# Moving two of the last four tile transposes from TensorE to the DMA queue in a fused AdaLN + quantised FFN kernel

## The chip, the cores and the metric

One core of one Trainium2 chip runs the whole kernel. The metric is the device time of one execution in microseconds (us), lower is better. Engines are named as in the profile: PE (TensorE, matmuls and transposes), PEld (its weight loads), DVE (VectorE), ACT (ScalarE), POOL (GpSimd) and SP (the engine whose queue issues nearly all DMAs; its rows are marked SPq).

## The reference

Cut to what is computed here (B = 2, S = 1024, D = 256, H = 1024; every quantity in fp32):

```
U = (cond @ W_dec + b_dec).reshape(B, 257, 30);  param = einsum('bik,kj->bij', U, V)
y = einsum('bsd,bde->bse', x, param[:, :-1]) + param[:, -1]        # per-batch linear map
quant_act(a)    = round(a * 127 / max|a| over a row), clipped, / the same scale
quant_weight(w) = round(w / mean|w|) clipped to -1..1, * mean|w|
h   = gelu(quant_act(y) @ quant_weight(w1).T)
out = x + quant_act(h) @ quant_weight(w2).T
```

## The kernel before, in words

The 2048 rows of x are 16 tiles of 128 rows. A tile n goes through: y (low rank, through z), the quantisation of y, a transpose of quantised y, the first product with w1 (`product_1`, L437, into `ps_h[n % 2]`), GELU with scale on ACT (L578, into `h_tile(n)`), the row maximum on DVE, 1/scale on DVE, the quantisation of h to whole numbers in fp16 on POOL (`quantise_h`, L347, into `hq_h[n % 4]`), a transpose of that 128x1024 tile into `hq_t[n % 6]`, the second product with w2 (`product_2`, L457, eight matmuls of 256 columns into `ps_o` for even and `ps_z` for odd tiles), and the output on DVE (`output`, L722: product times scale plus x), stored in pairs of tiles from SP (`store`, L266).

Up to the end of the first products the tiles go through in pairs; `pair_h_maximum` (L679) and `pair_scales` serve two tiles at once for tiles 0 to 13, tiles 14 and 15 have their own maximum (L698) and scales (L703, L706). Tile 15 is quantised in halves, the first by DVE (L778), the second by POOL (L364).

There are two ways for the transpose of quantised h. In the first, SP issues one DMA that transposes (`transpose_hq` of the sync block, L259): it waits for `hq_ready`, and `product_2` waits for its landing (`hqt_landed`). Tiles 0 to 11 go this way. In the second, PE transposes eight 128x128 blocks against an identity, in two halves of four (`transpose_hq` of the tensor block, L474), into PSUM, and ACT (L620) or DVE (`copy_late`, L729) copies each half to `hq_t`; `product_2` waits for `late_copied`. Tiles 12 to 15 (`LATE = NT - 4` and up) go this way. The six half copies of tiles 12, 13, of 14's first and of 15's second half are ACT's; 14's second and 15's first half are DVE's.

The order on each engine is written out by hand, and each engine takes its instructions in that order:

- PE, at the end (L531 to L545): product_2 of tiles 8 and 9, then transposes 12, product 10, transposes 13, product 11, transposes 14, product 12, transposes 15, product 13, product 14, product 15. `product_2(n)` waits for `out_ready >= n - 1` (L451), that is for the output of tile n - 2, which reads the same PSUM bank.
- DVE, at the end (L759 to L785): output 8, maximum and scales of 14, output 9, maximum and scales of 15, its half of the quantisation of 15 (L778), output 10, output 11, `copy_late(14, 1)`, `copy_late(15, 0)`, then outputs 12, 13, 14, 15.
- SP (L281 to L293): for each pair p the transposes of tiles 2p and 2p+1 (and of a y pair for p = 1 to 3), then from p = 3 on the store of tiles 2p-6 and 2p-5; at p = 6 there is no transpose, only the store of tiles 6 and 7. The stores of 8 and 9, 10 and 11, 12 and 13, 14, and 15 follow.
- POOL: the quantisation of tiles in order, which waits before tile n for the landing of the transpose of tile n - 4 (L345).

Of the kernel before, what the change touches and what calls it, by code (L numbers as in the profile page):

```python
# [26 lines left out]
def adaln_ffn(nc, x, x_tr, small, w_dec, w1_tr, w2_tr, out):  # L27
# [4 lines left out]
    NT = B * TPB  # L32
# [14 lines left out]
    LAG = 6  # L47

    PAIRS, AHEAD = 7, 3
# [2 lines left out]

    LATE_Y = NP - 1

    LATE = NT - 4

    x_v = x.rearrange("b (p t) c -> p b t c", t=TPB)
    out_v = out.rearrange("b (p t) c -> p b t c", t=TPB)
# [2 lines left out]
    with ctx:  # L61
# [3 lines left out]
        def pb(name, shape, dt=FP32):  # L65
            return ctx.enter_context(nc.psum_tensor(name, shape, dt))

        def sem(name):
            return ctx.enter_context(nc.semaphore(name))
# [59 lines left out]
        ps_h = [pb(f"ps_h{k}", [P, 2, 512]) for k in range(2)]  # L129
        ps_y = pb("ps_y", [P, 2, 512])  # L130
# [3 lines left out]
        def blocks(bank, n):  # L134
            return bank[:, 0:n * P // 2].bitcast(FP16).rearrange("p (c q) -> p c q", c=n)
# [14 lines left out]

        y_max = [y_of[p][:, :, D] for p in range(AHEAD)]

        late_bank = {LATE: ps_y, LATE + 1: ps_h[0], LATE + 2: ps_y, LATE + 3: ps_h[1]}
        ps_hqt = {n: [blocks(late_bank[n][:, half, :], HC // 2) for half in range(2)] for n in late_bank}
        o_of = [(ps_o, ps_z)[n % 2][:, 0:D] for n in range(NT)]

# [44 lines left out]
        gelu_done = sem("gelu_done")  # L201
# [12 lines left out]
        late_hqt = sem("late_hqt_half_done")  # L214
        late_copied = {n: [sem(f"late_hqt{n}_copied{half}") for half in range(2)] for n in range(LATE, NT)}
        last_hq = [sem(f"last_hq_ready{n}") for n in range(2)]
        store_done = [sem(f"store_done{k}") for k in range(NO)]

        def place(n):

            return n // TPB, n % TPB
# [14 lines left out]
        @block.sync  # L236
        def _(sp):
            def load_wdec(n):
                sp.dma_start(w_dec_all[:, starts[n]:starts[n + 1]], w_dec[:, starts[n]:starts[n + 1]]).then_inc(s_wdec[n], 16)  # L239

            def load_xt(n0, n1, done):
                sp.dma_start(x_t[:, n0:n1, :, :], x_tr[:, n0:n1, :, :]).then_inc(done, 16)  # L242

            def load_w2(n):
                part = slice(n * HC // 2, (n + 1) * HC // 2)
                sp.dma_start(w2_sb[:, part, :], w2_tr[:, part, :]).then_inc(s_w2[n], 16)

            def load_x(b, t0, t1, done):
                sp.dma_start(x_sb[:, b, t0:t1, :], x_v[:, b, t0:t1, :]).then_inc(done, 16)

            def transpose_yq(p):
                sp.wait_ge(yq_ready, 2 * p + 2)
                sp.dma_start_transpose(yq_t[:, p, :, :, :].rearrange("p t c q -> p (t c) q"), yq_flat[p % 2]).then_inc(yqt_landed[p % 2], 16)

            def transpose_hq(n):
                sp.wait_ge(hq_ready, n + 1)
                if n >= LAG:
                    sp.wait_ge(mm2_done, n - LAG + 1)
                sp.dma_start_transpose(hq_t[n % LAG][:, :, :], hq_h[n % NB][:, :]).then_inc(hqt_landed[n % LAG], 16)  # L259

            def store(n0, n1):

                b, t = place(n0)
                p, i = n0 // 2, n0 % 2
                sp.wait_ge(out_ready, n1)
                sp.dma_start(out_v[:, b, t:t + n1 - n0, :], o_sb[p % NO][:, i:i + n1 - n0, :]).then_inc(store_done[p % NO], 16)  # L266

            for a in range(DC):
                sp.dma_start(w1_sb[:, a, :], w1_tr[:, a, :]).then_inc(s_w1[a], 16)  # L269
            for n in range(LOADS):  # L270
                load_wdec(n)
            load_xt(0, 2, s_xt[0])
            load_xt(2, 4, s_xt[1])
            load_w2(0)
            load_xt(4, 8, s_xt[2])
            load_w2(1)
            load_xt(8, NT, s_xt[3])
            for b in range(B):
                load_x(b, 0, TPB, s_x[b])

            for p in range(PAIRS):  # L281
                if 2 * p < LATE:
                    transpose_hq(2 * p)
                if 1 <= p < LATE_Y - AHEAD:
                    transpose_yq(p + AHEAD)
                if 2 * p < LATE:
                    transpose_hq(2 * p + 1)
                if p >= LAG // 2:
                    store(2 * p - LAG, 2 * p - LAG + 2)
            for n in range(SINGLE - LAG, NT - 2, 2):  # L290
                store(n, n + 2)
            store(NT - 2, NT - 1)
            store(NT - 1, NT)  # L293
            for k in range(NO):
                sp.wait_ge(store_done[k], 16 * (NP // NO + (1 if k == (NP - 1) % NO else 0)))
# [73 lines left out]
        def _(pe):  # L369
# [32 lines left out]
            def product_y(p):  # L402

                pe.wait_ge(z_copied, p // 2 + 1)
                if p >= 2:
                    pe.wait_ge(yq_ready, 2 * p if p > 2 else 2)
                for i in range(2):
                    r = 32 * (2 * (p % 2) + i)
                    last = nc.tensor.matmul(y_of[p][:, i, 0:D], z_t[p // 2][r:r + K, :], v_sb[r:r + K, :], start=True, stop=True)  # L409
                last.then_inc(y_done, 1)  # L410

            def transpose_yq(n):
                p, i0, i1 = YQT_PARTS[n]
                pe.wait_ge(yq_ready, 2 * p + i1)
                if n > 0:
                    pe.wait_ge(yqt_copied, n)
                for c in range(DC * i0, DC * i1):
                    last = nc.tensor.transpose(ps_yqt[n][:, c - DC * i0, :], yq_flat[p % 2][:, c * P:(c + 1) * P], ident_f[:, :])
                last.then_inc(yqt_done, 1)
# [22 lines left out]
            def product_2(n):  # L442
                k = n % LAG
                if n == 0:
                    pe.wait_ge(yqt_copied, EARLY_YQT)
                    for part in range(2):
                        pe.wait_ge(s_w2q[part], 1)
                if n == 1:
                    pe.wait_ge(z_copied, NQD)
                if n >= 2:  # L450
                    pe.wait_ge(out_ready, n - 1)  # L451
                if n < LATE:
                    pe.wait_ge(hqt_landed[k], 16 * (n // LAG + 1))
                for t in range(HC):
                    if n >= LATE and t % (HC // 2) == 0:
                        pe.wait_ge(late_copied[n][t // (HC // 2)], 1)
                    last = nc.tensor.matmul(o_of[n], hq_t[k][:, t, :], w2_t[:, t, :], start=(t == 0), stop=(t == HC - 1))  # L457
                last.then_inc(mm2_done, 1)

            def transpose_hq(n, half):  # L460

                if n < NT - 1:
                    pe.wait_ge(hq_ready, n + 1)
                else:
                    pe.wait_ge(last_hq[half], 1)
                if n == LATE:
                    pe.wait_ge(yqt_copied, len(YQT_PARTS))
                elif n == LATE + 2:
                    pe.wait_ge(late_copied[LATE][half], 1)
                else:  # L470
                    pe.wait_ge(gelu_done, NT - 1 if n == LATE + 1 else NT)
                for t in range(HC // 2):
                    c = half * HC // 2 + t
                    last = nc.tensor.transpose(ps_hqt[n][half][:, t, :], hq_h[n % NB][:, c * P:(c + 1) * P], ident_f[:, :])  # L474
                last.then_inc(late_hqt, 1)
# [55 lines left out]
            for p in range(LAG // 2, NP):  # L531
                product_1(2 * p)
                if p + 2 < NP:
                    product_y(p + 2)
                product_1(2 * p + 1)
                if p == LATE_Y - 1:
                    transpose_yq(EARLY_YQT)
                product_2(2 * p - LAG)
                product_2(2 * p - LAG + 1)
            for n in range(LATE, NT):  # L540
                for half in range(2):
                    transpose_hq(n, half)
                product_2(n - 2)
            product_2(NT - 2)
            product_2(NT - 1)  # L545

        @block.scalar
        def _(act):
# [63 lines left out]
            for n in range(2 * NP - 4, NT):  # L612
                gelu(n)
                if n == 2 * LATE_Y - 1:
                    copy_yqt(EARLY_YQT)
            for n, half in ((LATE, 0), (LATE, 1), (LATE + 1, 0), (LATE + 1, 1), (LATE + 2, 0), (LATE + 3, 1)):
                act.wait_ge(late_hqt, 2 * (n - LATE) + half + 1)
                act.wait_ge(mm2_done, n - LAG + 1)
                part = slice(half * HC // 2, (half + 1) * HC // 2)
                nc.scalar.activation(hq_t[n % LAG][:, part, :].bitcast(I16), ps_hqt[n][half].bitcast(I16),  # L620
                                     ACT.Copy).then_inc(late_copied[n][half], 1)
# [210 lines left out]
```

## Time and profile before

| | us |
|---|---|
| median of 2 timed runs | 68.68 (68.15 and 69.2) |
| the profiled execution | 67.9 |
| its span, first to last instruction | 65.9 |
| last product_2 matmuls start / last output on DVE starts | 61.94 / 63.01 |

Times below are from the start of the span. A line of the timeline gives start, duration of the merged group, engine, source line, operation, output <- input, and how many instructions were merged; in brackets the idle time of the engine ahead of it and what ended it.

### The profile page before, as it was taken

The page shows a single profiled execution, that of the slowest core. Times are in us where ns is not written, and L with a number is a line of the kernel's source. Part 1 is how long each engine was busy: PE and PEld are TensorE (multiplying, and loading weights), DVE is VectorE, ACT ScalarE, POOL GpSimd, SP SyncE. Part 2 cuts the span into 40 slices and gives each one's busy share as a digit, 9 for nine tenths or more (in the row PEclk, how much of TensorE's full clock was granted, in tenths as well). Part 3 has the DMA queues.
Part 4 walks back from the last instruction along what each step waited for, and adds up shares of the span by engine and source line. Part 5 has one row for each costly group of instructions (what it writes and reads, how often), then busy time and mean ns, then how long its engine had stood idle before and what let it go on. Part 6 is the DMA issues. An engine that isn't in the chain of part 4 may idle for free.

```text
span 65.9 us, 1276 instructions
## 1 busy us (share of the span) xinstructions
PE 56.4 (86%) x445; PEld 29.8 (45%) x445; DVE 44.7 (68%) x92; ACT 35.3 (54%) x51; POOL 25.5 (39%) x42
## 2 busy tenths in 40 slices
PE   2998699998898697999978959999999998969920
PEld 0324123221333253544514823754848486959800
DVE  2000707475626868998999898599897989996530
ACT  3505103900035879989986736757959392853000
POOL 6300000000000112988969391590685929960000
PEclk9999999999999999999999999999999999999999
DMA  0899999999999999900979969789699999624062
GB/s 0 172 379 418 423 415 414 414 400 392 409 410 440 398 428 428 393 40 0 82 17 227 189 122 193 135 168 196 123 270 184 266 195 293 235 76 159 0 239 80
DMA packets 18341, 16.17 MB, mean 246 GB/s; under 512 B 14752, under 2 KB 15136, under 8 KB 17952
## 3 DMA queue, kind: packets, MB, share of 16 engines
q1 hardware_dynamic: 18192, 15.86, 78.8%
q10 hardware_dynamic: 144, 0.24, 1.9%
q8 instruction: 3, 0.05, 0.3%
q14 instruction: 2, 0.02, 0.1%
HBM read 10.47 MB, written 2.10 MB: 191 GB/s over the span
## 4 chain that ended last, share of the span: by engine, by line
PE 38%; DMA 23%; DVE 15%; SPq 10%; POOL 4%; issue 3%; ACT 2%; DVEq 0%
DMA x_t<-in_x_tr_dram 19%; PE ps_h L437 16%; PE ps_o L457 8%; PE ps_z L457 7%; SPq L239 6%; DMA yq_t<-y_q 4%; PE ps_y L409 4%; DVE pair_max L679 3%; DVE h_max L698 3%; POOL hq_h L347 3%; DVE o_sb L722 3%; ACT w_dec_all L578 2%; SPq L242 1%; SPq L269 1%; DVE ps_y L661 1%
## 5 line engine op out<-in xcount | busy, mean ns | idle before, releaser
L347 POOL TENSOR_SCALAR hq_h<-w_dec_all,pair_rcp 128x1024 f16<-128x1024 f32 x14 | 15.7, 1121 | 9.2 <-DVE pair_rcp L694 9.2
L437 PE MATMUL ps_h<-w_t,yq_t 128*128 128x512 f16 x64 | 16.0, 380 | 1.7 <-DVE yq_t L674 1.0
L679 DVE TENSOR_REDUCE pair_max<-w_dec_all 128x2 f32<-128x2048 f32 (+1 forms) x8 | 16.1, 2012 | 0.3 <-ACT w_dec_all L578 0.2
L578 ACT ACTIVATE w_dec_all<-ps_h,pair_c 128x1024 f32<-128x1024 f32 x10 | 10.9, 1113 | 6.1 <-PE ps_h L437 6.1
L372 PE MATMUL ps_h<-warm_h 128*128 128x512 bf16 x35 | 11.5, 446 | 1.3 <-POOL warm_h L299 1.3
L437 PEld LDWEIGHTS ps_h<-w_t,yq_t 128*128 128x128 f16 x64 | 5.4, 97 | 9.0 <-issue 2.3
L313 POOL TENSOR_TENSOR c<-y_inv,s 128x2 f32<-128x2 f32 x3 | 0.6, 195 | 22.6 <-DVE y_inv L666 22.6
L457 PE MATMUL ps_o<-w_t,hq_t 128*128 128x256 f16 x64 | 8.3, 273 | 0.5 <-DVE o_sb L722 0.5
L457 PE MATMUL ps_z<-w_t,hq_t 128*128 128x256 f16 x64 | 8.3, 273 | 0.0
L550 ACT ACTIVATE w_abs<-w_sb 128x1024 f32<-128x1024 f32 x3 | 3.2, 1053 | 9.2 <-DMA w_sb<-in_w_tr_dram 9.2
L457 PEld LDWEIGHTS ps_o<-w_t,hq_t 128*128 128x128 f16 x64 | 6.0, 98 | 2.3 <-DVE o_sb L722 0.7
L578 ACT ACTIVATE w_dec_all<-ps_h,c 128x1024 f32<-128x1024 f32 x6 | 6.7, 1121 | 0.2 <-PE ps_h L437 0.2
L457 PEld LDWEIGHTS ps_z<-w_t,hq_t 128*128 128x128 f16 x64 | 6.2, 98 | 0.7
L372 PEld LDWEIGHTS ps_h<-warm_h 128*128 128x128 bf16 x35 | 3.3, 116 | 7.0 <-issue 4.9
L409 PE MATMUL ps_y<-small_sb,z_t 30*128 30x256 f32 x28 | 4.9, 425 | 0.9 <-ACT y_q L567 0.8
L626 DVE TENSOR_REDUCE w_sum<-w_sb 128x1 f32<-128x1024 f32 x1 | 1.2, 1221 | 5.5 <-DMA w_sb<-in_w_tr_dram 5.5
L722 DVE SCALAR_TENSOR_TENSOR o_sb<-ps_o,pair_c,x_sb 128x256 f32<-128x256 f32 x7 | 3.4, 482 | 1.6 <-PE ps_o L457 1.5
L554 ACT ACTIVATE w_r<-w_sb,s_rcp 128x1024 int16<-128x1024 f32 x2 | 2.2, 1142 | 4.0 <-DVE s_rcp L636 4.0
L567 ACT ACTIVATE y_q<-ps_y,pair_rcp 128x256 f16<-128x256 f32 x10 | 4.2, 471 | 0.2 <-DVE pair_rcp L694 0.2
L397 PE MATMUL ps_z<-x_t,u_sb 128*30 128x128 f32 x64 | 3.2, 280 | 0.5 <-DMA x_t<-in_x_tr_dram 0.5
L684 DVE TENSOR_REDUCE pair_max<-ps_y 128x2 f32<-128x512 f32 x5 | 3.4, 683 | 0.2 <-PE ps_y L409 0.2
L722 DVE SCALAR_TENSOR_TENSOR o_sb<-ps_z,pair_c,x_sb 128x256 f32<-128x256 f32 x7 | 3.3, 478 | 0.3 <-PE ps_z L457 0.3
(74 smaller groups left out, 61.3 us busy)
## 6 DMA issues: line engine op xcount, KB each, us to landing
w_sb<-in_w_tr_dram SPq DMA_DIRECT2D x4, 512.0 KB, 8.9
x_sb<-in_x_dram SPq DMA_DIRECT2D x2, 1024.0 KB, 18.8
out_dram<-o_sb SPq DMA_DIRECT2D x7, 256.0 KB, 2.8
w_dec_all<-in_w_dec_dram SPq DMA_DIRECT2D x3, 512.0 KB, 7.7
w_dec_all<-in_w_dec_dram SPq DMA_DIRECT2D x3, 448.0 KB, 8.4
x_t<-in_x_tr_dram SPq DMA_DIRECT2D x1, 1024.0 KB, 16.4
w_dec_all<-in_w_dec_dram SPq DMA_DIRECT2D x1, 576.0 KB, 10.4
x_t<-in_x_tr_dram SPq DMA_DIRECT2D x2, 256.0 KB, 11.2
```

What stands on the lines that cost most here:

```text
L239: sp.dma_start(w_dec_all[:, starts[n]:starts[n + 1]], w_dec[:, starts[n]:starts[n + 1]]).then_inc(s_wdec[n], 16)
L347: pool.tensor_scalar(hq_h[n % NB][:, :], h_tile(n), scale, 1.0, ALU.mult, ALU.mult).then_inc(hq_ready, 1)
L372: nc.tensor.matmul(ps_idle, warm_h[:, 0:P], warm_h[:, :], start=True, stop=True)
L397: last = nc.tensor.matmul(ps_z[32 * i:32 * i + K, 0:P], u_sb[:, a, :, place(n)[0]], x_t[:, n, a, :], start=(a == 0), stop=(a == DC - 1))
L409: last = nc.tensor.matmul(y_of[p][:, i, 0:D], z_t[p // 2][r:r + K, :], v_sb[r:r + K, :], start=True, stop=True)
L437: last = nc.tensor.matmul(ps_h[k][:, half, :], yq_t[:, p, n % 2, c, :], w1_t[:, c, half * HALF:(half + 1) * HALF], start=(c == 0), stop=(c ...
L457: last = nc.tensor.matmul(o_of[n], hq_t[k][:, t, :], w2_t[:, t, :], start=(t == 0), stop=(t == HC - 1))
L567: nc.scalar.activation(y_q[p % 2][:, i, :], y_of[p][:, i, 0:D], ACT.Copy, scale=scale).then_inc(yq_ready, 1)
L578: nc.scalar.activation(h_tile(n), ps_h[n % 2][:, :, :].rearrange("p a n -> p (a n)"), ACT.Gelu, scale=c1_of(n)).then_inc(gelu_done, 1)
L679: nc.vector.tensor_reduce(pair_max[:, p, 2 + i0:2 + i1], h_pair[p % NH][:, i0:i1, :], AXX, ALU.max, apply_absolute_value=True).then_inc(pa ...
L684: nc.vector.tensor_reduce(pair_max[:, p, 0:2], ps_y[:, :, 0:D], AXX, ALU.max, apply_absolute_value=True).then_inc(pair_max_ready, 1)
L722: nc.vector.scalar_tensor_tensor(o_sb[p % NO][:, i, :], o_of[n], c2_of(n), x_sb[:, b, t, :], ALU.mult, ALU.add).then_inc(out_ready, 1)
```

## The change

Tiles 12 and 13 take the first way: SP issues two more transposing DMAs. `LATE` becomes NT - 2, so the transposes on PE and the copies are left for tiles 14 and 15 only; tile 14's banks are `ps_y`, tile 15's `ps_h[0]`. The copies on ACT are then 14's first and 15's second half; DVE's code is untouched. In SP's order the store of tiles 6 and 7 stands ahead of the transpose of tile 12. PE's order at the end becomes: products 8, 9, 10, 11, 12, transposes 14, product 13, transposes 15, product 14, product 15.

```diff
-    LATE = NT - 4
+    LATE = NT - 2
...
-        late_bank = {LATE: ps_y, LATE + 1: ps_h[0], LATE + 2: ps_y, LATE + 3: ps_h[1]}
+        late_bank = {LATE: ps_y, LATE + 1: ps_h[0]}
...
             for p in range(PAIRS):
-                if 2 * p < LATE:
-                    transpose_hq(2 * p)
+                if p == PAIRS - 1:
+                    store(2 * p - LAG, 2 * p - LAG + 2)
+                transpose_hq(2 * p)
                 if 1 <= p < LATE_Y - AHEAD:
                     transpose_yq(p + AHEAD)
-                if 2 * p < LATE:
-                    transpose_hq(2 * p + 1)
-                if p >= LAG // 2:
+                transpose_hq(2 * p + 1)
+                if LAG // 2 <= p < PAIRS - 1:
                     store(2 * p - LAG, 2 * p - LAG + 2)
...
                 if n == LATE:
                     pe.wait_ge(yqt_copied, len(YQT_PARTS))
-                elif n == LATE + 2:
-                    pe.wait_ge(late_copied[LATE][half], 1)
                 else:
-                    pe.wait_ge(gelu_done, NT - 1 if n == LATE + 1 else NT)
+                    pe.wait_ge(gelu_done, NT - 1)
...
+            for n in range(NT - LAG, LATE - 1):
+                product_2(n)
             for n in range(LATE, NT):
                 for half in range(2):
                     transpose_hq(n, half)
-                product_2(n - 2)
-            product_2(NT - 2)
+                product_2(n - 1)
             product_2(NT - 1)
...
-            for n, half in ((LATE, 0), (LATE, 1), (LATE + 1, 0), (LATE + 1, 1), (LATE + 2, 0), (LATE + 3, 1)):
+            for n, half in ((LATE, 0), (LATE + 1, 1)):
```

## Rows read from the trace of the kernel before

**Rows 1.** The page: busy time by engine, and the granted clock by slice.
```profile
PE 56.4 (86%) x445; PEld 29.8 (45%) x445; DVE 44.7 (68%) x92; ACT 35.3 (54%) x51; POOL 25.5 (39%) x42
...
PEclk9999999999999999999999999999999999999999
```

**Rows 2.** The chain that ended last, from 53 us: start, length, what.
```profile
53.98 0.48 DVE o_sb L722
...
56.38 1.14 DVE h_max L698
...
58.33 0.49 DVE o_sb L722
...
63.01 0.48 DVE o_sb L722
```

**Rows 3.** Timeline of PE, 55 to 63 us.
```profile
55.08 0.62 PE L474 MATMUL ps_y<-ident_f,hq_h 128*128 128x128 f16 x8 [0.27 <-POOL hq_h L347]
...
57.73 0.61 PE L474 MATMUL ps_y<-ident_f,hq_h 128*128 128x128 f16 x8
58.86 1.05 PE L457 MATMUL ps_o<-w_t,hq_t 128*128 128x256 f16 x8 [0.52 <-DVE o_sb L722]
59.75 0.61 PE L474 MATMUL ps_h<-ident_f,hq_h 128*128 128x128 f16 x8
60.19 1.04 PE L457 MATMUL ps_z<-w_t,hq_t 128*128 128x256 f16 x8
61.07 1.04 PE L457 MATMUL ps_o<-w_t,hq_t 128*128 128x256 f16 x8
61.94 1.04 PE L457 MATMUL ps_z<-w_t,hq_t 128*128 128x256 f16 x8
```

**Rows 4.** Timeline of DVE and ACT, 58 to 61 us.
```profile
58.15 0.60 ACT L620 ACTIVATE hq_t<-ps_y 128x512 int16<-128x512 int16 x1 [0.23 <-PE ps_y L474]
...
58.72 0.48 DVE L722 SCALAR_TENSOR_TENSOR o_sb<-ps_z,pair_c,x_sb 128x256 f32<-128x256 f32 x1
...
60.17 0.43 DVE L729 COPY hq_t<-ps_h 128x512 int16<-128x512 int16 x1 [0.64 <-PE ps_h L474]
...
60.51 0.47 DVE L722 SCALAR_TENSOR_TENSOR o_sb<-ps_o,pair_c,x_sb 128x256 f32<-128x256 f32 x1
```

**Rows 5.** Timeline of POOL and of SP's queue, 47 to 64 us.
```profile
47.12 0.58 SPq L266 DMA_DIRECT2D out_dram<-o_sb  x1
...
51.35 2.65 SPq L259 DMA_TRANSPOSE hq_t<-hq_h  x2
...
53.90 1.12 POOL L347 TENSOR_SCALAR hq_h<-w_dec_all,pair_rcp 128x1024 f16<-128x1024 f32 x1 [1.32 <-DVE pair_rcp L694]
...
54.05 9.81 SPq L266 DMA_DIRECT2D out_dram<-o_sb  x7
...
55.16 1.12 POOL L347 TENSOR_SCALAR hq_h<-w_dec_all,pair_rcp 128x1024 f16<-128x1024 f32 x1
```

**Rows 6.** One line's instructions, L259: all, then those of 47.5 to 48.2 us.
```profile
L259 SPq DMA_TRANSPOSE hq_t<-hq_h x12: 1252/1290/2480, 31.1 to 52.7; - x12
...
DMA to landing us min/median/max: 3.2/3.4/4.5
```
```profile
L259 SPq DMA_TRANSPOSE hq_t<-hq_h x1: 1287/1287/1287, 47.9 to 47.9; - x1
...
DMA to landing us min/median/max: 3.6/3.6/3.6
```

**Rows 7.** One line's instructions, L266 (stores), those that touch 54.6 to 55 us.
```profile
L266 SPq DMA_DIRECT2D out_dram<-o_sb x2: 436/503/570, 54.0 to 54.7; - x2
...
DMA to landing us min/median/max: 2.7/2.7/2.8
```

**Rows 8.** Timeline of PE, 1 to 8 us: the first matmuls of 512 columns.
```profile
1.31 4.02 PE L372 MATMUL ps_h<-warm_h 128*128 128x512 bf16 x9 [1.31 <-POOL warm_h L299]
...
5.97 1.67 PE L372 MATMUL ps_h<-warm_h 128*128 128x512 bf16 x7
```

## The prediction

> **What bounds the kernel now.** I read the page first, then the chain of waits for the last 12 us, then the timeline of PE, DVE and SP over the same stretch, and last the landing times of single DMAs. By the page PE is busy for 86% of the span [rows 1], which invites the thought that 16 transposes fewer must help. But an average says nothing of the tail, and everything that the diff touches lies behind 54 us. There the chain [rows 2] is not PE's. It goes through DVE: output 8 at 53.98, maximum of 14, output 9, maximum of 15 at 56.38, its scales and half quantisation, output 10 at 58.33, and only then PE: product 12 starts at 58.86, after PE sat idle for 0.52 us for exactly that output [rows 3]. From 58.86 to 63.01 PE works without a gap and is the bound: product 12, transposes 15, product 13, product 14, product 15, each at the moment when PE comes free [rows 3]. Then come the last output at 63.01, its store, and the end.
>
> So there are two stretches. Before 58.86 PE has slack and DVE decides; after 58.86 PE decides. What matters is on which side of 58.86 an instruction of PE stands before and after the change.
>
> **What is removed from PE, ACT and the banks.** Transposes 12 and 13 are 16 PE instructions. Eight of them take 0.44 us of PE's time (59.75 to the next product at 60.19 [rows 3]), so 0.9 us go. Both stood at 55 to 57 us, ahead of the idle 0.52 us, in the stretch where DVE decides. Product 12 waits for output 10, output 10 stands behind the maximum of 15 on DVE, and none of these waits for transposes 12 or 13. I cost the removal at nothing; what covers it is DVE's own work from 53.98 to 58.82. Four copies on ACT, about 0.60 us each [rows 4], go too; ACT has nothing else to do there, and nothing but products 12 and 13 waited for them, so also nothing. Bounds for all of this: 0 to 0.9 us gained, 0.9 only if PE were the bound before 58.86; the 0.52 us of idle time speak for the lower end, which I take.
>
> **What is added to SP's queue and the DMA rings.** SP ends issuing the transpose of tile 11 at 54.00 (51.35 + 2.65), stores tiles 4 and 5 from 54.05, and tiles 6 and 7 from 54.65 for 0.44 us, as before [rows 5, 7]; the store moved ahead of transpose 12 therefore costs transpose 12 nothing much, since tile 12 is quantised only at 53.90 + 1.12 = 55.02 [rows 5] and SP is free at 55.1. It issues 12 at 55.1 and 13, quantised at 56.28, at 56.4 (one issue takes 1.25 to 1.3 us [rows 6]). The store of 8 and 9 moves from 56.4 to 57.7; nobody waits for it before the end, and the later stores start at 59.2 at the earliest, so SP is free again. POOL waits for nothing new: tiles 14 and 15 wait for the landings of 10 and 11 in both kernels.
>
> Twelve transposes landed 3.2 to 4.5 us after their issue, half of them by 3.4 [rows 6]. The one nearest to ours is tile 8's, issued right behind a store (47.12 [rows 5]): 3.6 us [rows 6]. Tile 12 has two stores right ahead. It lands at 58.3 to 58.7, by 4.5 at 59.6; I take 58.7. Product 12 can't start before 58.86 anyhow, so the slack is only 0.1 to 0.2 us, but it is there. Tile 13 lands at 56.4 + 3.3 to 3.6 = 59.7 to 60.0, by 4.5 at 60.9; product 13 comes at 60.2 (below). Cost taken: nothing, bounds 0 to 0.8 us.
>
> The Trainium skill (DMA: Bandwidth & Descriptors, section "Queues, rings and completion order") says that each DMA engine consumes its descriptors in the order of the ring. By it tile 12's data can't move before those of the two stores, which land at 57.4 [rows 7]; tile 8's 3.6 against 3.2 without a store ahead agrees with that. By the rule the late landing is a case to count with; without it the 3.2 of a free ring would hold and the slack would be 0.5 us. The sum is the same by both, only that rival's chance differs.
>
> **What is moved on PE, the part that costs.** Transposes 14 stood at 57.73, in front of product 12, and were done while PE would have waited for output 10 anyhow [rows 3]. Now they stand behind product 12. Products 10, 11 and 12 have no transposes left to fill PE while DVE works: product 11 waits for output 9 and product 12 for output 10, so PE idles longer, and 12 still starts at 58.86. Then:
>
> - product 12 at 58.86; PE free at 59.75 (as before [rows 3]).
> - transposes 14 at 59.75 to 60.19: the 0.44 us that had been hidden.
> - product 13 at 60.19 (output 11, DVE at 58.72, was over at 59.20 [rows 4]); PE free at 61.07 (60.19 to 61.07 took one product before [rows 3]).
> - transposes 15 at 61.07. Before, they stood ahead of product 13; the new order puts them behind it.
>
> **What this does to DVE.** DVE's order holds `copy_late(14, 1)` and `copy_late(15, 0)` ahead of output 12. Before, transposes 15 began at 59.75, the copy at 60.17, output 12 at 60.51 [rows 3, 4]: 0.42 and 0.34 us. In the new kernel the copy of 14 goes at 60.4 to 60.8, then DVE stands in front of the copy of 15, and output 12, whose product is done at 59.9, stands behind it. Transposes 15 at 61.07 give the copy at 61.49 and output 12 at 61.83. Product 14 shares the bank with product 12 and waits for output 12: an output started at 58.33 let PE start at 58.86, 0.53 us later [rows 2, 3]. So product 14 starts at 61.83 + 0.53 = 62.36, not at 61.52 when PE is free: a new idle time of 0.84 us. Product 15 follows 0.87 later at 63.23 (61.07 to 61.94 before), and its output 1.07 after that (61.94 to 63.01 [rows 2, 3]), at 64.30.
>
> **The sum.** 64.30 - 63.01 = 1.29 us later: 0.44 for transposes 14 and 0.84 for DVE held in front of the copy of 15, nothing off for the rest. Behind the last output nothing changes (one output, one store, its landing). The span goes from 65.9 to 67.2, the profiled execution's 67.9 to 69.2. That execution was the fastest of the three shown (67.9, 68.15, 69.2; the median of the two timed ones is 68.68). I take their mean, 68.4, as the kernel's usual time, and so 69.7 for the new one: 1.9% slower.
>
> **Rivals.** *Late landing (slower, 70.2).* Products 12 and 13 wait for their DMAs. Everything behind moves one for one with the larger lateness: at 4.5 us tile 12 comes at 59.6, that is 0.75 too late, at 4.0 about 0.25; I take 0.5, hence 70.2. For it: two stores ahead where tile 8 had one, and a slack of under 0.2 us. Against: the median of the twelve is 3.4, and tile 8's with a store right ahead took 3.6 [rows 6]. It decides from a landing 3.75 us after issue on.
>
> *DVE is not held (same, 68.8).* If output 12 got in ahead of the copy of 15, only 0.44 is added. Against it is the plain order of DVE's code and the idle 0.64 us in front of the same copy before, while output 12's product (58.86 + 1.05 [rows 3]) was done 0.3 us ahead of that copy [rows 4].
>
> *PE's saved time comes off the end (not slower, 67.2).* The place is the start of product 12. If it could start when PE is free rather than at output 10, the removed and moved transposes count. PE is free of product 9 at about 54.7; products 10, 11 and 12 back to back would put 12 at 54.7 + 2 x 0.87 = 56.4, and with the 5.44 us that I count from its start to the last output (58.86 to 64.30) that output starts at 61.9, 1.2 us before the old 63.01. It decides where 12 starts before 63.01 - 5.44 = 57.57. Against it: tile 12's landing would have to come within 2.5 us of its issue, where the fastest of twelve took 3.2 [rows 6], and DVE's chain up to output 10 would have to be over 1.3 us earlier.
>
> *The clock falls (slower, 72 or more).* PE idles more between 54.7 and 58.86: it does three sets of transposes less. The clock was granted in full in every slice before [rows 1]. At the start nine matmuls of 512 columns took 4.02 us, later seven took 1.67 [rows 8]: at 1.2 GHz a piece takes about twice as long as at 2.4 GHz. From 58.86 PE has four products and two sets of transposes, 4 x 0.87 + 0.88 = 4.4 us, so up to 4.4 us more. Against it: products 10 and 11 still lie in that stretch. 11 comes when output 9 is over, as the maximum of 15 starts (56.38 [rows 2]), so the longest gap is 58.86 - 56.4 - 0.87, about 1.6 us.
> The Trainium skill (TensorE: Matmul & The Clock Gate, Part 4) says that transposes don't count as activity of PE in the way matmuls do. By that rule the ones that leave this stretch had held up nothing, and this rival is weaker; no row before shows it by itself.
>
> **How the numbers follow.** A measurement of this kernel can tell about 2%, 1.4 us, from no change, and the forecast of 1.29 lies just under it. Forecast as worked out, 1.0 to 1.6 us: 0.72, of which 0.42 within 2% and 0.30 over it. Late landing: 0.14 (0.12 over 2%). DVE not held: 0.07, within. Clock: 0.03, over. PE's time off the end: 0.04, of which 0.03 faster by over 2%. Together faster 0.03, within 2% 0.52, slower 0.45 (0.30 + 0.12 + 0.03). The range: low end 1.0 us over a 67.8 run, 68.8; high end 1.3 + 0.4 over a 69.2 run, about 71.0. Outside are the faster case, the clock and the ends of the scatter.
>
> **What would show it in the new profile.** PE with 16 instructions fewer, ACT with 4, SP with 14 transposes of h. Product 12 at 58.9, held by DVE's output, with idle gaps ahead of products 11 and 12 that sum to about 2.4 us. Transposes 14 right behind product 12, transposes 15 behind product 13, DVE idle in front of its last copy, and a wait of product 14 for DVE of 0.8 us. Last output at 64.3. Tile 12's landing under 3.75 us. The prediction is wrong if product 12 starts elsewhere than at 58.9, if product 14 follows transposes 15 without a gap, or if PEclk falls.

## The result, and the profile after

| | us |
|---|---|
| kernel before | 68.87 median of 10 (67.81 to 70.88) |
| changed kernel | 70.86 median of 11 (69.3 to 71.26) |
| ratio | 1.0193, interval 1.0123 to 1.0263 |
| profiled execution of the changed kernel / its span | 71.39 / 69.3 |

The changed kernel's times fall into two groups, 69.3 to 69.9 (five) and 70.86 to 71.26 (six). A ratio, here and below, compares only those executions of each kernel that lie within 1.5% of its own fastest, with the kernel before timed again beside each experiment; so the ratio above is made from the lower group, while the median and the profiled execution belong to the upper one. Two things have to be explained: 1.3 us between the kernel before (five executions, 67.81 to 68.71) and the lower group, and another 1.5 us up to the upper group. The kernel before scatters as well: four of its ten executions took 69.03 to 69.41 and one took 70.88, so a part of the distance to the upper group need not be the change's.

The page of the changed kernel, busy time by engine: 16 instructions of PE and 4 of ACT are gone, as announced.

```profile
PE 55.6 (80%) x429; PEld 28.7 (41%) x429; DVE 44.6 (64%) x92; ACT 32.9 (47%) x47; POOL 25.5 (37%) x42
```

The end of its timeline, PE (start, length, engine, line, operation; in brackets the idle time ahead and what ended it):

```profile
56.93 1.03 PE L457 MATMUL ps_o<-w_t,hq_t 128*128 128x256 f16 x8 [1.56 <-DVE o_sb L721]
...
61.01 1.03 PE L457 MATMUL ps_o<-w_t,hq_t 128*128 128x256 f16 x8 [1.89 <-DMA hq_t<-hq_h]
...
61.88 0.61 PE L472 MATMUL ps_y<-ident_f,hq_h 128*128 128x128 f16 x8
...
62.33 1.04 PE L457 MATMUL ps_z<-w_t,hq_t 128*128 128x256 f16 x8
...
63.20 0.61 PE L472 MATMUL ps_h<-ident_f,hq_h 128*128 128x128 f16 x8
...
64.50 1.05 PE L457 MATMUL ps_o<-w_t,hq_t 128*128 128x256 f16 x8 [0.69 <-DVE o_sb L721]
...
65.38 1.04 PE L457 MATMUL ps_z<-w_t,hq_t 128*128 128x256 f16 x8
```

and DVE over the same stretch:

```profile
54.53 0.48 DVE L721 SCALAR_TENSOR_TENSOR o_sb<-ps_o,pair_c,x_sb 128x256 f32<-128x256 f32 x1 [0.17 <-PE ps_o L457]
...
58.88 0.48 DVE L721 SCALAR_TENSOR_TENSOR o_sb<-ps_o,pair_c,x_sb 128x256 f32<-128x256 f32 x1
...
63.63 0.42 DVE L728 COPY hq_t<-ps_h 128x512 int16<-128x512 int16 x1 [0.67 <-PE ps_h L472]
...
63.97 0.47 DVE L721 SCALAR_TENSOR_TENSOR o_sb<-ps_o,pair_c,x_sb 128x256 f32<-128x256 f32 x1
...
66.46 0.48 DVE L721 SCALAR_TENSOR_TENSOR o_sb<-ps_z,c,x_sb 128x256 f32<-128x256 f32 x1 [0.39 <-PE ps_z L457]
```

The last output starts at 66.46 instead of 63.01 [rows 2], 3.45 us later. Three pieces make it up. Output 8 is 0.55 us later (54.53 against 53.98), from the stretch ahead of everything that the change touches; it stood at 54.55 in a trace with the old order too (output 10 early, below), so nothing says that this piece is the change's. Product 12 waits, not for DVE as in [rows 3], but for its DMA: output 10 at 58.88 would have let it start 0.53 later, at 59.41, and it started at 61.01, 1.60 us late. From product 12 to the last output it takes 66.46 - 61.01 = 5.45 us instead of 63.01 - 58.86 = 4.15, that is 1.30 more: transposes 14 right behind product 12, transposes 15 behind product 13, DVE in front of the copy of 15, output 12 behind that copy, product 14 idle for 0.69 us. 0.55 + 1.60 + 1.30 = 3.45. (The bracket of product 10, "1.56 <-DVE o_sb", names the wrong engine: output 8 was over at 55.01, while tile 10's transpose, issued at 51.91, landed 4.9 us later, at 56.8. Product 10 waited for its DMA as well, but output 10 still came 4.35 us behind output 8, as before, so this wait cost nothing.)

Why is tile 12 late? SP's part of the timeline, to be held against [rows 5]:

```profile
51.91 4.14 SPq L259 DMA_TRANSPOSE hq_t<-hq_h  x2
...
56.10 1.06 SPq L266 DMA_DIRECT2D out_dram<-o_sb  x2
...
57.26 2.93 SPq L259 DMA_TRANSPOSE hq_t<-hq_h  x2
```

SP took 4.14 us for transposes 10 and 11 (2.65 before), so transpose 12 was issued at 57.26 and not at 55.1, or 55.65 with the 0.55 us that everything stood later. Transpose 11 by itself, issue and landing, and then transpose 12 (one line's instructions, of two short windows):

```profile
L259 SPq DMA_TRANSPOSE hq_t<-hq_h x1: 2715/2715/2715, 53.3 to 53.3; - x1
...
DMA to landing us min/median/max: 4.6/4.6/4.6
```
```profile
L259 SPq DMA_TRANSPOSE hq_t<-hq_h x1: 1297/1297/1297, 57.3 to 57.3; - x1
...
DMA to landing us min/median/max: 3.6/3.6/3.6
```

Tile 12's own landing took 3.6 us, as forecast. Its issue was 1.6 us late, of which 1.46 us are transpose 11 in front of it, stretched from 1.26 to 2.7 us. The view of the DMA queues for 53.2 to 55.2 us shows what ran then (40 slices of 0.05 us, then packets by queue):

```profile
GB/s 205 205 205 210 517 210 236 189 205 205 164 77 41 31 5 0 0 0 0 0 0 0 0 0 0 0 0 0 0 0 0 0 0 0 5 5 10 10 5 10
...
q1 hardware_dynamic: 476, 0.12, 152.0%
q8 instruction: 1, 0.02, 4.8%
```

A single transfer on the instruction queue (16 KB, in the fifth slice) comes into a running transpose. It kept one of the 16 engines for 1.5 us (4.8% of 16 engines over 2 us), and from about 53.9 to 54.9 us, until it was over, the view shows nothing else being moved. In the kernel before there was such a transfer too, but at 56.9 us, when no transpose was left in the rings.

### The profile page after: what moved, and what is told of

Read it like the earlier page. It is cut to its first block, busy times and chain, and to the rows that moved or that the text cites. A ratio compares the mean times of both kernels' runs of the same rounds, so it can differ in the third digit from the quotient of the medians.

```text
span 69.3 us, 1236 instructions
## 1 busy us (share of the span) xinstructions
PE 55.6 (80%) x429; PEld 28.7 (41%) x429; DVE 44.6 (64%) x92; ACT 32.9 (47%) x47; POOL 25.5 (37%) x42
## 4 chain that ended last, share of the span: by engine, by line
DMA 24%; issue 19%; POOL 18%; PE 15%; DVE 9%; SPq 9%; ACT 2%; DVEq 0%; POOLq 0%
DMA x_t<-in_x_tr_dram 18%; POOL hq_h L347 16%; SPq L239 6%; DMA hq_t<-hq_h 5%; PE ps_h L437 4%; DVE pair_max L678 3%; PE ps_o L457 3%; PE ps_z L457 3%; PE ps_y L409 2%; ACT w_dec_all L577 2%; POOL pair_c L321 1%; DVE o_sb L721 1%; SPq L242 1%; SPq L269 1%; DVE ps_y L660 1%
## 5 line engine op out<-in xcount | busy, mean ns | idle before, releaser
L619 ACT ACTIVATE hq_t<-ps_y 128x512 int16<-128x512 int16 x1 | 0.6, 597 | 7.4 <-PE ps_y L472 7.4
```

## The experiments

Two theories. The *order theory* is the forecast's: transposes 14 and 15 behind products 12 and 13 cost 0.44 + 0.84 us. The *landing theory*: products 12 and 13 now hang on two DMAs at the end of a chain in SP's queue, and when something in that chain is stretched, the end moves with it.

**PE's order put back in the changed kernel.**

```diff
-            for n in range(NT - LAG, LATE - 1):
+            for n in range(NT - LAG, LATE - 2):
                 product_2(n)
...
-                product_2(n - 1)
+                product_2(n - 2)
+            product_2(NT - 2)
             product_2(NT - 1)
```

> The changed kernel with PE's order put back: transposes 14 ahead of product 12, transposes 15 ahead of product 13; tiles 12 and 13 stay in the DMA queue. Order theory (the loss is 0.44 us of transposes 14 behind product 12 plus 0.84 us of DVE held in front of the copy of 15): where tile 12 lands in time, product 12 at about 58.9, last output on DVE at about 63.0, span 65.9, so the time of the kernel before, 0 to 0.3 us off. Landing theory (products 12 and 13 wait for their DMAs): it stays 1 to 2 us over the kernel before in the executions where tile 12 lands late, and there product 12 is ended by a wait for DMA hq_t. If both hold: a mean 0.5 to 1 us over the kernel before, with a spread of 1.5 us between executions.

Measured: median 69.7 (69.36 to 70.91, 6 runs), ratio 1.0203, interval 1.0138 to 1.0269, so by the ratio no better than the changed kernel. PE's timeline, in an execution of 69.61 us:

```profile
60.58 1.03 PE L457 MATMUL ps_o<-w_t,hq_t 128*128 128x256 f16 x8 [1.43 <-DMA hq_t<-hq_h]
```

The last output follows at 64.71, 4.13 us later: the 1.3 us of the order are back, and what the ratio still holds in this trace is the late tile. Output 10 began at 58.59, so product 12 was 60.58 - 59.12 = 1.46 us late for its DMA, and transpose 11 had again been stretched, to 2.6 us, with a transfer of the instruction queue at 53.1. The mean of the six, 69.9, is 1.0 us over the mean of the kernel before, at the upper end of what was expected, and none of the six came down to the 68.0 to 68.5 that an execution with tile 12 in time would have had. The changed kernel itself, timed again beside it (below), had a mean of 71.6.

**PE's order changed in the kernel before**, no DMA added:

```diff
-            for n in range(LATE, NT):
+            for n in range(LATE, NT - 2):
                 ...
                 product_2(n - 2)
-            product_2(NT - 2)
+            product_2(NT - 4)
+            for n in range(NT - 2, NT):
+                for half in range(2):
+                    transpose_hq(n, half)
+                product_2(n - 1)
             product_2(NT - 1)
```

> The kernel before with only PE's order changed: transposes 14 behind product 12, transposes 15 behind product 13, as in the changed kernel; all four last tiles are still transposed on PE, no DMA is added. Order theory: 1.29 us more than the kernel before, last output on DVE at about 64.3, product 14 idle 0.8 us for DVE's output 12; ratio 1.019. Landing theory alone (the order costs nothing, only the two added DMAs do): the time of the kernel before, ratio 1.00.

Measured: median 69.63 (69.24 to 70.7), ratio 1.0199, interval 1.0133 to 1.0265.

```profile
58.93 1.05 PE L457 MATMUL ps_o<-w_t,hq_t 128*128 128x256 f16 x8 [0.97 <-DVE o_sb L726]
...
62.43 1.05 PE L457 MATMUL ps_o<-w_t,hq_t 128*128 128x256 f16 x8 [0.69 <-DVE o_sb L726]
```

Product 12 to 14 takes 3.50 us, and the last output starts at 64.39, 5.46 after product 12. The order alone, without any DMA, costs what the forecast gave to the whole change.

**Output 12 ahead of the copy of 15 on DVE, in the changed kernel:**

```diff
             copy_late(NT - 2, 1)
+            output(NT - 4)
             copy_late(NT - 1, 0)
-            for n in range(NT - 4, NT):
+            for n in range(NT - 3, NT):
```

> The changed kernel with one swap on DVE: output 12 ahead of the copy of tile 15's first half. Order theory: the 0.84 us of idle PE ahead of product 14 goes, of which the copy itself (0.4 us, now behind output 12) may hold product 15 by nothing; 0.8 us less than the changed kernel, 0.44 us more than the kernel before where tile 12 lands in time. Rival (product 14 waits for the transposed tile or for something else than output 12): no change against the changed kernel. Landing theory: product 12 is late by up to 1.6 us in some executions all the same.

Measured: ratio 1.0052, interval 0.9986 to 1.0118 (median 70.28, 68.15 to 72.82, 13 runs). Product 12 started at 60.79, late for its DMA by 1.2 us, and then

```profile
62.65 0.48 DVE L721 SCALAR_TENSOR_TENSOR o_sb<-ps_o,pair_c,x_sb 128x256 f32<-128x256 f32 x1
...
63.41 0.42 DVE L728 COPY hq_t<-ps_h 128x512 int16<-128x512 int16 x1 [0.28 <-PE ps_h L472]
...
65.38 0.48 DVE L721 SCALAR_TENSOR_TENSOR o_sb<-ps_z,c,x_sb 128x256 f32<-128x256 f32 x1 [0.39 <-PE ps_z L457]
```

65.38 - 60.79 = 4.59 us: the 4.15 of the kernel before plus 0.44, and 0.86 less than the changed kernel. So the two terms of the sum are each shown. The ratio of 1.0052 rests on the five lowest of the 13 executions (68.15 to 69.0); the other eight, 69.83 and up, hold the late tile or something else, and the trace (70.28) is one of them.

**The changed kernel once more**, as the control:

> The changed kernel once more, as the control of this job and for the landing of tile 12 in another execution. Order theory: from the start of product 12 to the last output on DVE 5.44 us, whenever product 12 starts. Landing theory: the DMA transpose in flight while a 16 KB transfer of the instruction queue runs takes 1.5 us longer than the others; where that transfer falls between 53 and 59 us product 12 waits for DMA hq_t, where it falls elsewhere product 12 waits for DVE's output 10 and starts 0.5 us after that output's start.

Measured: median 71.57 (69.39 to 73.06, 6 runs; one of the six in the lower group, where it had been five of eleven). Here the whole stretch stood 2 us later already at output 8, with PE's granted clock at 0.73 from 40 to 44 us. Output 10 began at 60.96 and product 12 at 62.57, idle 1.51 us for DMA hq_t: late by 1.1. The transfer of the instruction queue came at 57.0, and it was the store of tiles 4 and 5 that SP took 1.45 us to issue instead of 0.57.

**Does the length of PE's program set the moment of that transfer?** Sixteen matmuls of two columns, at the end and, in another kernel, at the start of PE's program:

```diff
+            for _ in range(16):
+                nc.tensor.matmul(ps_idle[:, 0:2], warm_h[:, 0:P], warm_h[:, 0:2], start=True, stop=True)
```

> The changed kernel with 16 tiny matmuls (2 columns, 32 PE instructions with their weight loads) behind product 15, so that PE's program is about as long as that of the kernel before; nothing waits for them. Length theory (the moment of the 16 KB transfers on the instruction queue follows from the length of PE's program): the second and third transfer move from about 35.7 and 53.3 us to about 32.3 and 56.9, transpose 11 is issued in 1.3 us instead of 2.7, and the wait of product 12 for DMA hq_t changes its size; the later transfer may hit transposes 12 and 13 instead, with product 12 or 13 late by 0.5 to 1.5 us. Order rival (the transfers move because PE's late order changed): they stay at 35.7 and 53.3. In both 5.4 us from product 12 to the last output.

> The changed kernel with the same 16 tiny matmuls at the very start of PE's program, where PE waits for its first load. Length theory: as with the tiny matmuls at the end, the transfers move to about 32.3 and 56.9. Position theory (a transfer starts when PE reaches a fixed instruction): against the changed kernel they come earlier by 32 PE instructions, about 1.5 to 2 us, so at about 34 and 51.5, and hit transposes 9 or 10, whose tiles have more than 1 us of slack; product 12 may then start in time at about 59. Work up to 54 us otherwise unchanged.

Measured: at the end 70.91 (69.38 to 71.35, 4 runs), transfers at 35.9 and 54.3 us instead of the 32.3 and 56.9 of the length theory, product 12 late by 1.1 us. At the start 72.14 (71.24 to 76.08, 4 runs), ratio 1.0435, interval 1.0343 to 1.0526, transfers at 34.8 and 51.9, near the 34 and 51.5 of the position theory, transpose 9 stretched to 2.2 us; but there PE's clock was granted at 0.75 from 20 to 24 us and output 8 came 2.4 us late, so this kernel decides little by itself. Both theories fall with two traces of one kernel (the last experiment below): there the second and third transfer came at 32.3 and 56.9 us in one execution and at 35.6 and 55.7 in the other, after 213 and 390 of PE's matmuls in the first and after 237 and 348 in the second. Neither the length of PE's program nor a fixed place in it sets the moment alone. That product 12 was still late for DMA by 1.1 us shows only that slack of over 1 us for tile 9 doesn't end the chain: it goes on through SP's queue.

**SP's order: both stores behind transpose 13.**

```diff
             for p in range(PAIRS):
-                if p == PAIRS - 1:
-                    store(2 * p - LAG, 2 * p - LAG + 2)
                 transpose_hq(2 * p)
...
-                if LAG // 2 <= p < PAIRS - 1:
+                if LAG // 2 <= p < PAIRS - 2:
                     store(2 * p - LAG, 2 * p - LAG + 2)
+            store(SINGLE - LAG - 4, SINGLE - LAG - 2)
+            store(SINGLE - LAG - 2, SINGLE - LAG)
```

> The changed kernel with SP's order altered: the stores of tiles 4 and 5 and of 6 and 7 both stand behind the transpose of tile 13 instead of ahead of that of tile 12. Landing theory: where transpose 11's issue is held up to 56.0, transpose 12 is issued at 56.1 instead of 57.3, lands by 59.7, and product 12 starts 1.1 us earlier than in the changed kernel's profile (about 59.9 instead of 61.0); the upper group of times comes down by about 1 us, the lower group (69.3 to 69.9) stays. Rival (what is late is the transfer itself, not its place in the queue): product 12 is as late as before. Risk: output 12 waits for the landing of store 4 and 5, up to 0.5 us lost again.

Measured: median 69.8 (68.74 to 71.73, 12 runs), ratio 1.0118, interval 1.0057 to 1.0178. The profiled execution was one in which tile 12 was in time:

```profile
58.41 1.05 PE L457 MATMUL ps_o<-w_t,hq_t 128*128 128x256 f16 x8 [1.38 <-DVE o_sb L721]
...
61.91 1.05 PE L457 MATMUL ps_o<-w_t,hq_t 128*128 128x256 f16 x8 [0.69 <-DVE o_sb L721]
```

Output 8 began at 53.53, product 12 4.88 us later as before (58.86 - 53.98), product 14 3.50 behind it and the last output at 63.87, 5.46 behind product 12. That is the forecast's picture to 0.1 us. The transfer of the instruction queue came at 60.3, when the transposes were through. Whether the place in the queue counts when SP is late stays open: the two stores take 1.1 us ahead of transpose 12, but this trace doesn't show a stretched transpose, and the lower median is the only witness (the ratio's interval overlaps the changed kernel's). That the lowest times, 68.74 and 68.76, came under the changed kernel's lowest, 69.3, was not expected; 0.45 us of it is output 8, which stood that much earlier in this trace than in the kernel before.

**Output 10 early, in the kernel before:**

```diff
                 h_maximum(n)
+                if n == NT - 1:
+                    output(NT - 6)
                 h_scales(n)
...
-            output(NT - 6)
             output(NT - 5)
```

> The kernel before with output 10 on DVE moved ahead of the scales of tile 15 (behind its maximum); nothing else. Order theory (DVE's output 10 sets the start of product 12, PE has slack before it): output 10 starts at 57.5, product 12 at 58.2 as PE comes free of transposes 14, 0.7 us earlier than before; tile 15's quantisation comes 0.4 us later and may hold its second half of transposes for 0.3 us; last output 0.3 to 0.6 us earlier, ratio about 0.993. Rival (PE, or the copies of tile 12, set product 12): product 12 stays at 58.9 and the delayed scales of 15 make it slower by up to 0.4 us.

Measured: ratio 0.9872, interval 0.9783 to 0.996. It rests on two of six executions (67.33 and 67.77; the kernel before beside it had 67.45 to 68.46), and the median of all six is 68.64 against 68.46, so the times leave a gain unclear. The trace is plainer.

```profile
58.30 0.61 PE L474 MATMUL ps_y<-ident_f,hq_h 128*128 128x128 f16 x8
58.75 1.04 PE L457 MATMUL ps_o<-w_t,hq_t 128*128 128x256 f16 x8
```

Product 12 follows transposes 14 without a gap; counted from output 8 (54.55) it starts 4.20 us later instead of 4.88, and the last output (62.91) 8.36 us later instead of 9.03. In the kernel before, DVE's order was the bound ahead of product 12, and transposes 12 and 13 on PE were free.

**The best surroundings for the two DMAs.** Tiles 12 and 13 by the queue, with PE's order put back, both stores behind, and output 10 early (the edits shown above together):

> Tiles 12 and 13 by the queue, but with everything mended that cost something: transposes 14 and 15 of PE ahead of products 12 and 13 as in the kernel before, the stores of tiles 4 to 7 behind transpose 13, and DVE's output 10 ahead of the scales of tile 15. Order theory alone: product 12 starts at 58.05 when output 10 lets it (PE has no transposes 12 and 13 to do), so 0.1 to 0.3 us better than the kernel before with output 10 early, ratio to the kernel before about 0.985. Landing theory: product 12 now waits for its DMA instead (tile 12 lands 58.3 to 58.7 in undisturbed executions, over 59 in disturbed ones), so the transfer is the bound as soon as DVE is not: ratio 0.99 to 1.00, and never better than the kernel before with output 10 early.

Measured: median 69.54 (68.67 to 71.58, 6 runs), ratio 1.0173, interval 1.0101 to 1.0246, where the landing theory had said 0.99 to 1.00.

```profile
58.55 1.03 PE L457 MATMUL ps_o<-w_t,hq_t 128*128 128x256 f16 x8 [0.35 <-DMA hq_t<-hq_h]
...
61.56 1.03 PE L457 MATMUL ps_z<-w_t,hq_t 128*128 128x256 f16 x8 [1.53 <-DMA hq_t<-hq_h]
```

Now the DMAs are the bound for both products. Tile 13's transpose was in the rings when the instruction queue's transfer came at 59.4, and it landed 4.9 us after its issue, which made product 13 1.7 us late (61.56 instead of 58.55 + 1.33). The stores placed behind had a price too: DVE's output 12 stood 1.70 us for the landing of a store, though it held product 14 by less than 0.1 us here. The sum is a loss: 1.7% over the kernel before, lowest execution 68.67 against 67.66, while the same DVE order with the transposes on PE cost nothing.

**One more DMA transpose ahead of tile 11's**, in the kernel before and in the changed one (a quantised half of w2 into a spare tile; nothing waits for it but the end):

```diff
+                if p == 5:
+                    sp.dma_start_transpose(spare[:, :, :], w2_t[:, 0:HC // 2, :].rearrange("p t c -> p (t c)")).then_inc(s_spare, 16)
                 transpose_hq(2 * p + 1)
```

> The kernel before with one more DMA transpose of a 128x1024 tile (quantised w2 into a spare tile that nothing reads) in SP's queue ahead of the transpose of tile 11, so that tile 11 lands 1.3 us later. Landing theory (the kernel before has slack for tile 11, as product 12 waits for DVE anyway): product 11 starts 0.5 us later, product 12 at about 58.9 as before; ratio 1.000 to 1.005. Rival (a later landing moves the end in this kernel as well, so the added sensitivity is not the change's): 0.8 to 1.3 us more, ratio 1.012 to 1.02.

> The changed kernel with the same extra DMA transpose ahead of that of tile 11. Landing theory: transposes 12 and 13 are issued 1.3 us later, tile 12 lands at about 60, and product 12 waits for it: 1.1 to 1.3 us over the changed kernel in executions where it would have been in time, so a lowest time near 70.5 and a median 72; with two transfers of disturbance added up, more. Rival (the slack behind DVE takes it up as in the kernel before): the changed kernel's own times, 69.3 lowest.

Measured: kernel before with it, ratio 1.0025, interval 0.9957 to 1.0093 (median 69.48, 68.08 to 72.25, 10 runs); changed kernel with it, ratio 1.0642, interval 1.054 to 1.0745 (median 72.51, lowest 72.06, 4 runs). By the ratios the same 1.3 us in SP's queue costs 0.2 us in the one and 3 us in the other (1.0642 / 1.0193 is 4.4% of 69). But the first ratio rests on two of ten executions (68.08 and 68.46); the other eight took 69.23 and more, and the median of all ten is 1.45 us over that of the kernel before beside it (69.48 against 68.03). The 0.2 us are therefore what the best executions show, and that the slack is there in every one isn't shown. In its trace, where the instruction queue's transfer at 56.9 us stretched transpose 11 to 2.2 us on top, products 10 and 11 each waited 0.6 us for their DMA, DVE waited 0.46 us for the landing of 11 ahead of its half of tile 15, and the last output (66.68) came 9.86 us behind output 8 (56.82) instead of 9.03: 0.83 us. In the changed kernel with it, where no such transfer came near a transpose, that distance is 13.32 us (67.12 - 53.80) against the 10.34 of an execution in time (63.87 - 53.53, stores behind): 2.98 us, where 1.1 to 1.3 were expected. The trace shows of what:

```profile
57.38 1.03 PE L462 MATMUL ps_z<-w_t,hq_t 128*128 128x256 f16 x8 [1.68 <-DMA hq_t<-hq_h]
60.34 1.86 PE L462 MATMUL ps_o<-w_t,hq_t 128*128 128x256 f16 x8 [1.92 <-DMA hq_t<-hq_h]
62.00 1.06 PE L477 MATMUL ps_y<-ident_f,hq_h 128*128 128x128 f16 x8
```

and by windows (length, busy time by engine with counts, granted clock, DMA share, GB/s):

```profile
58.40:60.30 1.90, 0.01 (x1) 0.00 (x0) 0.61 (x2) 0.00 (x0) 0.55 (x2) 0.84 1.08 186
60.30:62.80 2.50, 2.46 (x16) 1.97 (x17) 0.00 (x0) 0.14 (x1) 0.00 (x0) 0.50 0.79 248
```

Product 12 was 1.67 us late (60.34, with output 10 at 58.14 + 0.53), and then PE's clock was at 0.50, which is 1.2 GHz: the eight matmuls took 1.86 us instead of 1.03, and product 12 to the last output (67.12) 6.78 us instead of 5.45. 1.67 + 1.33 is the 3.0. Waits of 1.7 and 1.9 us came ahead of the fall, and with it the rival of the falling clock. (One of the four executions, 72.87 us, has a mean granted clock of 1.00, so not every one need have paid it.)

**The kernel before once more**, for a second trace:

> The kernel before once more, for a second trace. Landing theory: if the 16 KB transfers of the instruction queue fall at about 35.7 and 53.4 us here, one transpose or store issue is stretched by 1 us or more but product 12 still waits for DVE's output 10 and starts 0.53 us after that output's start; if they fall at 32.3 and 56.9 as in the first trace, nothing of theirs touches a transpose behind 50 us. In both 4.15 us from product 12 to the last output. Rival (the moment of the transfers is the same in every execution of one kernel): 32.3 and 56.9.

Measured: 69.56 median (68.08 to 70.62, 4 runs). This time the transfer came at 55.7, in transpose 11:

```profile
L259 SPq DMA_TRANSPOSE hq_t<-hq_h x1: 2037/2037/2037, 55.6 to 55.6; - x1
...
DMA to landing us min/median/max: 3.9/3.9/3.9
```
```profile
61.07 0.48 DVE L722 SCALAR_TENSOR_TENSOR o_sb<-ps_o,pair_c,x_sb 128x256 f32<-128x256 f32 x1
...
61.61 1.05 PE L457 MATMUL ps_o<-w_t,hq_t 128*128 128x256 f16 x8 [0.20 <-DVE o_sb L722]
```

Transpose 11 was stretched to 2.0 us, and product 12 started 0.54 us after output 10 all the same, with the last output at 65.76, 4.15 later. The last output is 9.03 us behind output 8 (56.73), exactly as in the first trace: this stretch of 0.8 us the kernel before takes up in full. (This execution was long for another reason: PE's clock was granted at 0.58 from 40 to 44 us.) The rival, that one kernel has the transfer always at the same moment, falls too.

## Why the prediction was right or wrong

*The bound.* That product 12 is set by DVE's output 10 and that PE has slack before it was right: with transposes 12 and 13 removed and the tile in time, product 12 starts 4.88 us behind output 8 as before (stores behind), and with output 10 moved earlier it starts 0.68 us sooner.

*Removed work at nothing, moved work at 0.44 + 0.84.* Right, both terms: 4.15 us from product 12 to the last output became 5.45 (1.30 against the forecast 1.29), 4.59 with the DVE hold taken away, 4.13 with PE's order back, and 5.46 in the kernel before with PE's new order, whose ratio is 1.0199. The changed kernel's 1.0193 agrees with that sum; its lower group has no trace, and the kernel with PE's order put back shows that 1.02 can come from a late tile as well.

*Two DMAs at nothing.* This is the step that failed, and one of the prediction's own signs of being wrong came true with it: product 12 did not start at 58.9, nor 4.88 us behind output 8, but at 61.01, 6.48 us behind it. I took SP to be free of transpose 11 at 54.0, from one trace, and put the risk on tile 12's own landing time. That one was right (3.6 us). What gave was the issue: 57.3 instead of 55.1, 1.6 us of it beyond the 0.55 that everything stood later, because SP's queue passes on every delay, and transpose 12 has transpose 11 and two stores in front. I had the bounds as 0 to 0.8 us with the rival at 0.5 us and a chance of 0.14. Measured was a product 12 late by 1.1 to 1.6 us in each of the six traces of kernels with the changed kernel's SP order and no DMA added (1.60, and 1.46, 1.2, 1.1, 1.1, 1.1 in the order of the experiments), and 6 of 11 timed runs lie 1.5 us over the others. One of the six traces, that with PE's order put back, is of an execution of 69.61 us, in the lower half of its kernel's, so the late tile is not a thing of long executions alone. So the median of 70.86 lies 1.2 us over the forecast of 69.7, though the interval of the ratio holds the forecast 1.9%. The signal was in my own rows: the longest issue of [rows 6], 2.48 us against a median of 1.29, which the prediction passes over. It is the transpose issued at 32.4 us, right behind that trace's own transfer on the instruction queue at 32.3.

*The Trainium skill's rule on the rings* (DMA: Bandwidth & Descriptors, "Queues, rings and completion order") was drawn on for the landing: descriptors are consumed in the order of the ring, so two stores ahead were to make tile 12 land late. The trace shows no such delay, as tile 12 landed in 3.6 us, no later than tile 8 with one store ahead; the delay lay ahead of the ring, in SP's issues.

*The clock.* It didn't fall in the changed kernel's trace (1.00 in every 4 us from 20 to 68). It did with 1.3 us more in the queue, where it cost 1.33 us; so this rival wasn't idle, only further off. The prediction read the price of 1.2 GHz from [rows 8], a stretch in which the granted clock stands in full; the 1.86 us against 1.03 of that experiment are the row that shows it.

*The range* of 68.8 to 71.0 held the median by 0.14 us, and that is luck: its high end was the order's 1.3 us and 0.4 over the longest execution then known, without any late tile.

*What stays open:* what decides in which execution the transfer of the instruction queue meets a transpose. It came at 56.9 and 55.7 us in two traces of one kernel. That it causes the stretching is inferred from its falling together with it. In all 14 traces a second transfer comes at 32 to 38 us among the early transposes, and in each the transpose then being issued, or the next one, takes 1.6 to 2.7 us instead of about 1.3. The third transfer came within 2.9 us of a transpose's issue in nine traces, and there the issue at that moment or the next, a transpose or a store, took 1.4 to 2.7 us; in the other five it came 3.7 us or more behind the last transpose's issue, and no issue was stretched. No run moved it alone. The lower group of the changed kernel has no trace; its picture is taken from the kernel with the stores behind.

## What to carry to other kernels

Before work is moved off a busy engine, look which engine ends the wait behind it: here PE was at 86% and had slack exactly where it was relieved, while the new order pushed two hidden pieces of it behind the wait, and one of them held an in-order DVE. A tile that goes by a queue depends on everything issued ahead of it in that queue, so its slack must cover the longest issue in the trace, not the median. Putting output 10 in front of scales that nobody waits for yet brought the last output 0.67 us nearer to output 8 in its trace; the move of two tiles brought nothing in any.

## What was not expected of the hardware

One 16 KB transfer on the instruction queue in the middle of a DMA transpose went with a stretch of the issue from 1.26 to 2.7 us and with 1 us in which the transposes moved nothing, though the transfer itself kept only one of the 16 engines, for 1.5 us. PE at 1.2 GHz came after waits of 1.68 and 1.92 us with a single product between them, while a stretch with waits of 1.56 and 1.89 us and two products had kept 2.4 GHz.
